# A Perceiver kernel with a moved table load and separate buffers for the last attention group

**Profile.** The page is one execution under the profiler, slowest core; times in us unless marked ns, Lnnn a source line. Parts: engine busy times, 40 slices in busy tenths (PEclk is TensorE's granted clock), DMA queues, the critical chain, the costliest instruction groups (busy, mean ns, idle before and its releaser), DMA issues.

```text
span 231.3 us, 4173 instructions
## 1 busy us (share of the span) xinstructions
PE 220.9 (96%) x1547; PEld 193.1 (83%) x1547; DVE 143.0 (62%) x343; ACT 142.3 (62%) x259; POOL 124.1 (54%) x82
## 2 busy tenths in 40 slices
PE   8999979999999999889989999989999999999994
PEld 7757858888888887779879999864789999999993
DVE  2246646666666667536995776434343759887783
ACT  5157677777777775636776555555316847777570
POOL 1139858889998888730799930300000544555550
PEclk9999999999999999999999999999999999999999
DMA  6999999999999704999980000000000686960000
GB/s 187 368 425 421 411 418 420 419 413 419 417 418 417 310 8 143 418 422 422 412 364 9 1 3 0 3 0 0 1 3 0 195 347 231 414 268 1 3 0 23
DMA packets 8532, 52.94 MB, mean 229 GB/s; under 512 B 953, under 2 KB 1218, under 8 KB 6466
## 3 DMA queue, kind: packets, MB, share of 16 engines
q1 hardware_dynamic: 8514, 52.69, 56.8%
HBM read 52.56 MB, written 0.13 MB: 228 GB/s over the span
## 4 chain that ended last, share of the span: by engine, by line
PE 74%; DVE 10%; DMA 7%; ACT 4%; issue 2%; POOL 2%; ACTq 1%; DVEq 0%; POOLq 0%
PE psum L474 26%; PE psum L554 11%; PE psum L808 8%; DMA late_sb<-in_ctx_T 7%; PE psum L469 6%; PE psum L530 5%; PE psum L465 3%; PE psum L688 3%; PE psum L701 3%; DVE work L1237 2%; POOL ctx_lo L382 2%; PE psum L731 2%; PE psum L572 1%; DVE ring L1304 1%; PE psum L759 1%
## 5 line engine op out<-in xcount | busy, mean ns | idle before, releaser
L382 POOL TENSOR_TENSOR ctx_lo<-ring,ctx_hi 128x1792 fp32r<-128x1792 f32 x13 | 52.6, 4045 | 14.1 <-ACT ctx_hi L874 14.1
L457 POOL TENSOR_TENSOR h_lo<-ring,h_hi 128x512 fp32r<-128x512 f32 x16 | 24.7, 1546 | 54.5 <-ACT h_hi L1072 48.4
L474 PE MATMUL psum<-late_sb,work 128*128 128x448 f32 x68 | 27.9, 542 | 0.7 <-DMA late_sb<-in_ctx_T 0.7
L474 PE MATMUL psum<-xT,late_sb 128*128 128x128 f32 x224 | 26.4, 276 | 0.1
L474 PEld LDWEIGHTS psum<-xT,late_sb 128*128 128x128 f32 x224 | 25.6, 192 | 0.3 <-DVE xT L1418 0.3
L881 ACT ACTIVATE probsT_hi<-psum 128x512 fp32r<-128x512 f32 (+1 forms) x28 | 13.7, 541 | 19.4 <-PE psum L469 18.1
L874 ACT ACTIVATE ctx_hi<-ring 128x1792 fp32r<-128x1792 f32 x13 | 22.1, 1701 | 3.5 <-DMA ring<-in_ctx 3.5
L1132 DVE TENSOR_REDUCE smalls<-psum 128x1 f32<-128x896 f32 x14 | 15.3, 1092 | 14.3 <-PE psum L530 9.1
L1156 DVE TENSOR_TENSOR probsT_lo<-psum,probsT_hi 128x512 fp32r<-128x512 f32 (+1 forms) x28 | 16.2, 619 | 8.5 <-ACT probsT_hi L881 8.4
L474 PEld LDWEIGHTS psum<-late_sb,work 128*128 128x128 f32 x68 | 11.9, 190 | 9.1 <-issue 8.7
L469 PE MATMUL psum<-early_sb,work 128*128 128x128 f32 x122 | 17.1, 274 | 0.2 <-ACT work L1026 0.2
(11 more groups left out here) (265 smaller groups left out, 492.4 us busy)
## 6 DMA issues: line engine op xcount, KB each, us to landing
late_sb<-in_ctx_T SPq DMA_DIRECT2D x14, 896.0 KB, 14.0
ring<-in_ctx SPq DMA_DIRECT2D x14, 896.0 KB, 13.2
late_sb<-in_late SPq DMA_DIRECT2D x10, 825.0 KB, 10.8
late_sb<-in_experts SPq DMA_DIRECT2D x8, 1024.0 KB, 10.3
late_slots<-in_experts SPq DMA_DIRECT2D x8, 1024.0 KB, 12.3
early_sb<-in_early SPq DMA_DIRECT2D x1, 512.0 KB, 3.8
early_sb<-in_early SPq DMA_DIRECT2D x1, 465.0 KB, 17.9
work<-in_levels SPq DMA_DIRECT2D x1, 416.0 KB, 20.2
```

What stands on the lines that cost most here:

```text
L382: nc.gpsimd.tensor_tensor(ctxNv[1][:, r % 2], ring[:, r], ctxNv[0][:, r % 2], ALU.subtract).then_inc(s["ctx_lo"], 1)
L457: nc.gpsimd.tensor_tensor(hT[1][:, e % 2, at, :], h32[:, at, :], hT[0][:, e % 2, at, :], ALU.subtract).then_inc(s["h_lo_done"], 1)
L474: last = nc.tensor.matmul(o, lhs(c), rhs(c), start=(c == 0), stop=(c == n - 1))
```

**Starting point.**

| what | value |
| --- | --- |
| time, median of 3 runs | 231.6 us (231.24 to 232.49) |
| profiled execution: its own time, its span | 233.11 us, 231.3 us |
| TensorE busy | 220.9 us (96%) |
| DVE, ACT, GpSimd busy | 143.0, 142.3, 124.1 us |
| granted TensorE clock | full speed over the whole span |
| rate of all DMA from 12 to 75 us | 411 to 425 GB/s in every slice |
| DMA busy from 81 to 87 us | 0 tenths |
| one context load (ctx or its transpose) | 896 KB, x14 each |
| tables: in_early (last part), in_levels | 465 KB, 416 KB |
| one late weight part | 825 KB, x10 |
| one expert load | 1024 KB, x16 |

**Task.**

```python
def xattn(query, ref, Wq, bq, Wk, bk, Wv, bv):   # query 128 x 256, ref 12544 x 256
    Q = query @ Wq + bq
    K = ref @ Wk + bk
    V = ref @ Wv + bv
    scores = jnp.einsum('bqh,bkh->bqk', Q, K)
    attn = jax.nn.softmax(scores, axis=-1) * norm_fact
    return jnp.einsum('bqk,bkh->bqh', attn, V)

x = x + xattn(_layernorm(x), ctx_1024, ...)
x = x + attn(_layernorm(x), ...)    # gated delta rule, 8 experts of width 128
x = x + ffn(_layernorm(x), ...)     # 8 experts of width 1024
```

**Modification.** The tables are issued behind the context loads of group 7, and the first five late weight parts behind those of groups 8 to 12, one each. After the scores, two experts are loaded first, and the other late weights only once the whole PV work is done. The last group gets its own probability tile and its own split tiles (in free slots of the ring and in the buffers of the split transposed context), its transposes go to banks 0 and 1 and stand before the PV block of group 12 instead of inside it, and ACT and DVE take their work in another order.

```diff
--- before.py
+++ after.py
@@ -62,6 +62,7 @@
 EXPERT_N = DC * FF + FC * D
 LATE_PARTS = 10
 FIRST_PARTS = 5
+TABLES_AT = 3
 W_SLOTS = 2
 PART_N = -(-LATE_USED // LATE_PARTS)
 LATE_N = PART_N * LATE_PARTS
@@ -88,6 +89,9 @@
         with ExitStack() as overlay:
             w2_hi, h_hi = [overlay.enter_context(nc.sbuf_tensor(name, [P, cols], F32R)) for name, cols in
                            (("w2_hi", 2 * FC * D), ("h_hi", 2 * FF))]
+        with ExitStack() as overlay:
+            overlay.enter_context(nc.sbuf_tensor("other_groups", [P, 3 * GT * D], F32))
+            PT_last = [overlay.enter_context(nc.sbuf_tensor(f"probsT_last_{part}", [P, GK], F32R)) for part in ("hi", "lo")]
         R1 = sb("ring", RING * GT * D)
 
 
@@ -150,6 +154,9 @@
         ctxNv = [part[:, :].rearrange("p (b t d) -> p b t d", b=2, d=D) for part in ctxN]
         Tv = [part[:, :].rearrange("p (b c k) -> p b c k", b=2, c=DC) for part in T_parts]
         probsT = [part[:, :].rearrange("p (t q) -> p t q", q=T) for part in PT]
+        probs_last = R1[:, 2 * GT * D:2 * GT * D + GK]
+        probsT_last = [part[:, :].rearrange("p (t q) -> p t q", q=T) for part in PT_last]
+        ctx_last = [part[:, :].rearrange("p (t d) -> p t d", d=D) for part in T_parts]
 
         AW = R1[:, 0:2048].rearrange("p (h a t) -> p h a t", h=HV, a=2)
         DT = R1[:, 2048:3072].rearrange("p (h t) -> p h t", h=HV)
@@ -332,23 +339,25 @@
                 group_T(r, r)
                 group(r - 1, r - 1)
             group(RING - 1, RING - 1)
-            early_part(2, "tables_in")
-            sp.dma_start(level_sb, levels).then_inc(s["tables_in"], 16)
-
             next_T(0, 0)
             for i in range(NG - RING):
                 if i + 1 < NG - RING:
                     next_T(i + 1, (i + 1) % RING)
                 next_N(i, i % RING)
-                if i % 2 == 0:
-                    part(i // 2, "late_in")
+                if i == TABLES_AT:
+                    early_part(2, "tables_in")
+                    sp.dma_start(level_sb, levels).then_inc(s["tables_in"], 16)
+                if TABLES_AT < i <= TABLES_AT + FIRST_PARTS:
+                    part(i - TABLES_AT - 1, "late_in")
 
             sp.wait_ge(s["scores_ready"], NG)
+            for j in range(W_SLOTS):
+                expert_w1(j)
+                expert_w2(j)
+            sp.wait_ge(s["pv_done"], NG)
             for i in range(FIRST_PARTS, LATE_PARTS):
                 part(i, "late2_in")
-            for j in range(SLOTS):
-                if j == W_SLOTS:
-                    sp.wait_ge(s["pv_done"], NG)
+            for j in range(W_SLOTS, SLOTS):
                 expert_w1(j)
                 expert_w2(j)
 
@@ -403,7 +412,7 @@
                     pool.wait_ge(s["ctx_hi"], g + 1)
                 else:
                     pool.wait_ge(s["last_hi"], 1)
-                nc.gpsimd.tensor_tensor(ctxNv[1][:, g % 2, at], ring[:, g % RING, at], ctxNv[0][:, g % 2, at], ALU.subtract).then_inc(s["ctx_lo"], 1)
+                nc.gpsimd.tensor_tensor(ctx_last[1][:, at], ring[:, g % RING, at], ctx_last[0][:, at], ALU.subtract).then_inc(s["ctx_lo"], 1)
 
             pool.wait_ge(s["pv_done"], NG)
             pool.wait_ge(s["early_in"], 16)
@@ -531,30 +540,29 @@
                                                 start=(i == 0), stop=(i == len(terms) - 1))
                 last.then_inc(s["scores_ready"], 1)
 
-            def probs_transposes(g, first=False):
+            def probs_transposes(g, first=False, last=False):
                 pe.wait_ge(s["exp_done"], g + 1)
-                if not first:
+                if not first and not last:
                     pe.wait_ge(s["probsT_lo"], g * 2)
+                held = probs_last if last else probs
                 for q, tiles in ((0, range(0, 4)), (1, range(4, 7))):
-                    transposes([(bank[4 + q][:, (t % 4) * P:(t % 4 + 1) * P], probs[:, t * P:(t + 1) * P]) for t in tiles],
+                    o = bank[q if last else 4 + q]
+                    transposes([(o[:, (t % 4) * P:(t % 4 + 1) * P], held[:, t * P:(t + 1) * P]) for t in tiles],
                                s["probs_transposed"])
 
-            def attend(g, r, first=0, end=3 * GT):
-
-                if first == 0:
-                    pe.wait_ge(s["acc_done"], g + 1)
-                    pe.wait_ge(s["ctx_lo"], g + 1)
+            def attend(g, r):
+
+                pe.wait_ge(s["acc_done"], g + 1)
+                pe.wait_ge(s["ctx_lo"], g + 1)
                 terms = [(t, a, b) for tiles in (range(4), range(4, GT)) for a, b in ((0, 0), (0, 1), (1, 0)) for t in tiles]
-                for i in range(first, end):
-                    t, a, b = terms[i]
+                for i, (t, a, b) in enumerate(terms):
                     if t % 4 == 0 and (a, b) == (0, 0):
                         pe.wait_ge(s["probsT_hi"], g * 2 + t // 4 + 1)
                     if t % 4 == 0 and a == 1:
                         pe.wait_ge(s["probsT_lo"], g * 2 + t // 4 + 1)
                     last = nc.tensor.matmul(bank[6 + r % 2][:, 0:D], probsT[a][:, t, :], ctxNv[b][:, r % 2, t, :],
                                             start=(i == 0), stop=(i == len(terms) - 1))
-                if end == 3 * GT:
-                    last.then_inc(s["pv_done"], 1)
+                last.then_inc(s["pv_done"], 1)
 
             def attend_last(g, r):
 
@@ -569,7 +577,7 @@
                                 pe.wait_ge(s["probsT_lo"] if a == 1 else s["probsT_hi"], g * 2 + t // 4 + 1)
                             if (t, a, b) == (4, 0, 0):
                                 pe.wait_ge(s["last_hi"], 1)
-                        last = nc.tensor.matmul(bank[6 + r % 2][:, 0:D], probsT[a][:, t, :], ctxNv[b][:, r % 2, t, :],
+                        last = nc.tensor.matmul(bank[6 + r % 2][:, 0:D], probsT_last[a][:, t, :], ctx_last[b][:, t, :],
                                                 start=((t, a, b) == (0, 0, 0)), stop=((t, a, b) == (GT - 1, 0, 1)))
                 last.then_inc(s["pv_done"], 1)
 
@@ -586,9 +594,8 @@
                 scores(g + 2, (g + 2) % RING, 16 * ((g + 2) // RING + 1))
                 attend(g, g % RING)
                 probs_transposes(g + 1)
-            attend(NG - 2, (NG - 2) % RING, end=18)
-            probs_transposes(NG - 1)
-            attend(NG - 2, (NG - 2) % RING, first=18)
+            probs_transposes(NG - 1, last=True)
+            attend(NG - 2, (NG - 2) % RING)
             attend_last(NG - 1, (NG - 1) % RING)
 
             pe.wait_ge(s["tables_in"], 16)
@@ -903,13 +910,22 @@
                 probs_hi_parts(g + 1)
                 ctx_hi_parts(g + 2, (g + 2) % RING, 16 * ((g + 2) // RING + 1))
             exps(NG - 2, (NG - 2) % RING)
-            probs_hi_parts(NG - 2)
             g, at = NG - 1, slice(0, 4)
             act.wait_ge(ctx_in[g % RING], 16 * (g // RING + 1))
-            act.wait_ge(s["pv_done"], g - 1)
-            nc.scalar.activation(ctxNv[0][:, g % 2, at], ring[:, g % RING, at], ACT.Copy).then_inc(s["ctx_hi"], 1)
-            exps(NG - 1, (NG - 1) % RING)
-            probs_hi_parts(NG - 1)
+            act.wait_ge(s["scores_ready"], NG)
+            nc.scalar.activation(ctx_last[0][:, at], ring[:, g % RING, at], ACT.Copy).then_inc(s["ctx_hi"], 1)
+            b, r = g % 2, g % RING
+            act.wait_ge(s["max_ready"], g + 1)
+            nc.scalar.activation(probs_last.rearrange("p (z k) -> p z k", z=2), psum[:, 2 * b:2 * b + 2, 0:HALF], ACT.Exp,
+                                 bias=s_("nb", b, b + 1), accum_out=s_("rowsum", b, b + 1)).then_inc(s["exp_done"], 1)
+            probs_hi_parts(NG - 2)
+            act.wait_ge(s["acc_done"], g + 1)
+            nc.scalar.activation(s_("al", b, b + 1), s_("M", (r + 1) % RING, (r + 1) % RING + 1), ACT.Exp, scale=-1.0,
+                                 bias=s_("M", r, r + 1)).then_inc(s["alpha_done"], 1)
+            for q, tiles in ((0, 4), (1, 3)):
+                act.wait_ge(s["probs_transposed"], g * 2 + (q + 1))
+                nc.scalar.activation(probsT_last[0][:, 4 * q:4 * q + tiles, :], bank[q][:, 0:tiles * P].rearrange("p (t q) -> p t q", q=T),
+                                     ACT.Copy).then_inc(s["probsT_hi"], 1)
 
             for c in range(DC):
                 act.wait_ge(s["o_T"], c + 1)
@@ -1177,16 +1193,18 @@
             ctxT_lo_rest(g + 2, (g + 2) % RING)
             maxima(g + 2, (g + 2) % RING)
             sums(g + 1, (g + 1) % 2)
-            accumulate(g, g % 2)
             at = slice(4, GT)
             dve.wait_ge(ctx_in[(NG - 1) % RING], 16 * ((NG - 1) // RING + 1))
-            dve.wait_ge(s["pv_done"], g + 1)
-            V.tensor_copy(ctxNv[0][:, (NG - 1) % 2, at], ring[:, (NG - 1) % RING, at]).then_inc(s["last_hi"], 1)
+            V.tensor_copy(ctx_last[0][:, at], ring[:, (NG - 1) % RING, at]).then_inc(s["last_hi"], 1)
+            accumulate(g, g % 2)
             probs_lo_parts(g + 1)
             g = NG - 1
             sums(g, g % 2)
```

(5 more changed lines are left out.)

**After the run.** The edit saved 1.0% of the run time.

| | before | after |
| --- | --- | --- |
| time, median of 20 runs | 231.82 us | 229.62 us |
| lowest and highest run | 231.10, 233.56 us | 229.26, 231.62 us |
| profiled execution: its own time, its span | 233.11, 231.3 us | 229.84, 228.1 us |

The ratio is 0.990, 95% interval 0.988 to 0.992: 1.9 to 2.8 us faster. The two profiled executions lie 3.27 us apart, more than the upper end of that. The one of before took 1.3 us more than the median of its kernel, and the runs of before spread over 2.5 us. After the change 18 of 20 runs lie between 229.26 and 230.02 us.

A forecast was written before the change was run, and what follows sets the result against it. The prediction took TensorE to bound the attention loop, one group each 6.09 us. From 231.6 us it subtracted 1.5 us for the front and 1.5 us for the end of the attention, giving 228.6 us, between 227.5 and 230.3.

The forecast's parts named there:

- the front: PV blocks of groups 1 and 2 start 7.79 us apart instead of 6.09, 1.7 us lost; 1.5 us counted as won.
- the end of the attention: TensorE's waits before the PV blocks of groups 12 and 13 go: 1.3 us, perhaps 1.6, taken as 1.5.
- The cause at the front: Tables of 465 + 416 KB, about 2.1 us, queue ahead of group 4's transposed context; behind group 7 they no longer do.
- two waits: TensorE idles 0.51 us before group 12's PV block and 0.78 us before group 13's; both were to go.
- the first wait: TensorE's 0.51 us before group 12's PV block, to be filled by the seven transposes of group 13.
- the second: TensorE's 0.78 us before group 13's PV block, to go as its probabilities are split while group 12 is attended.
- The strongest way to the other side: From group 8, rounds of 6.4 us transfer against 6.09 us TensorE: five wait, kernel about 233 us; slower 0.03.

**Why the prediction was right about the places and too high at the front.**

The prediction gave 228.6 us, in a range of 227.5 to 230.3, from two gains of 1.5 us each. The kernel took 229.62 us against 231.82: 2.2 us of gain where 3.0 were forecast, inside the range and 1.0 us above the forecast.

**The main cause of the measured gain** is twofold. The larger share is the end of the attention: with a tile and banks of its own for the last group, and the late weights issued later, the time from the start of group 11's PV block to the end of the kernel fell from 144.31 to 142.72 us, 1.6 us, the same to within 0.05 us in seven profiled executions, with and without the change. The tile and the later weights were not run apart; the trace puts 1.45 of the 1.6 us at the last two groups, where the tile acts. The smaller share is the front: with the tables no longer ahead of the transposed context of group 4, the stall before group 2's PV block is gone, worth 0.95 us (0.6 to 1.6) in the median when done alone. Another run of both together measured 2.3 us.

**The cause at the front was named rightly.** The prediction said that 881 KB of tables stood in the queue ahead of the load that TensorE waits for. With only the tables moved, and the late weights left where they were, the kernel took 231.27 us against 232.14, and groups 1 and 2 stood 6.11 us apart, the pace of all other rounds. The load came even earlier than predicted: ACT could begin to split it at 27.09 us in the changed kernel, with no wait, where the prediction had it landing near 28.3.

**The size at the front was the mis-sized term.** The prediction took a stall of 1.7 us from one profile, and counted 1.5 us of it as won in the median. A second profile of the same unchanged kernel had a stall of 0.35 us, and one of the kernel with the new end and the old front had 0.66. The profiled execution of before took 233.11 us against a median of 231.6 in the runs then known (231.8 in the twenty later ones), and that excess of 1.3 to 1.5 us was in plain sight: the second profile, 1.26 us shorter, has a stall shorter by 1.35. A stall on a load that arrives just too late varies with each arrival (here ACT, which makes the high part of it, could start at 30.4 us in one execution and at 29.19 in the other; the reason for the difference is not shown). The stall less the excess would have been 0.2 to 0.4 us, and the measured 0.95 lies above that: the excess shows that 1.7 us was too much for the median, but does not give its size.

**The end was sized rightly, in part by luck.** The prediction counted two waits, 0.51 and 0.78 us, guessed 1.3 to 1.6 us and took 1.5. From group 12's PV block to the transposes of O the kernel went from 7.62 to 6.17 us, 1.45. The mechanism was the one named, but the parts are others: the first wait was filled with transposes that take 0.76 us, not 0.51, the second gave its 0.78, a new wait took 0.35 back, and 0.26 came from rows that stand closer. A further 0.14 us, which was in no sum, came in the first mixture of experts, where four DVE products that TensorE waits for took 1.12 us instead of 1.26; why is not shown. The new wait of 0.35 us, inside the block of group 12, was not foreseen. DVE's copy of half the last context group was moved ahead and took 2.29 us instead of 1.12; it held up the low parts that TensorE needed. With the copy behind them the wait went and the time from group 11's block to the end fell by another 0.27 us, from 142.73 to 142.46.

**The strongest way to the other side did not come.** The prediction feared that the queue would fall behind from group 8 on, in rounds that carry 2.68 MB, 6.4 us of transfer. Timeline of the changed kernel, TensorE, first PV products of groups 4 to 11: the late parts are issued in rounds 4 to 8, and the loads of groups 8 to 12 beside them are used up to round 11:

```profile
44.57 0.64 PE L563 MATMUL psum<-ctx_hi,probsT_hi 128*128 128x256 f32 x4
...
50.61 0.63 PE L563 MATMUL psum<-ctx_hi,probsT_hi 128*128 128x256 f32 x4
...
56.72 0.63 PE L563 MATMUL psum<-ctx_hi,probsT_hi 128*128 128x256 f32 x4
...
62.74 0.64 PE L563 MATMUL psum<-ctx_hi,probsT_hi 128*128 128x256 f32 x4
...
68.85 0.63 PE L563 MATMUL psum<-ctx_hi,probsT_hi 128*128 128x256 f32 x4
...
74.93 0.63 PE L563 MATMUL psum<-ctx_hi,probsT_hi 128*128 128x256 f32 x4
...
81.03 0.64 PE L563 MATMUL psum<-ctx_hi,probsT_hi 128*128 128x256 f32 x4
...
87.11 0.63 PE L563 MATMUL psum<-ctx_hi,probsT_hi 128*128 128x256 f32 x4
```

The distances are 6.02 to 6.11 us, with no bracket: a round of 6.4 us against 6.07 would cost the queue 0.3 us a round (an estimate), and by then the loads are far enough ahead for no wait to show. The order of the late weights and experts behind the attention costs nothing that shows either: no wait of TensorE for a load appears in this trace.

**What stays open.** The scatter of the arrivals was seen, not explained. Three executions of the changed kernel, and two of variants with the tables moved, took 1.8 to 2.0 us more than their median. In the one that was profiled TensorE as a whole ran slowly until about 10 us: the first projections took 2.08 and 1.66 us instead of 1.16 each, and four small matmuls that wait for no load 0.69 us instead of 0.45. The profile gives the granted clock as full there, so it does not say why, and whether the other four long executions have this cause is not shown.

**What to carry to other kernels.**

Before a gap in one profile goes into a sum, compare the profiled execution's own time with the median: here it took 1.3 us more, and that excess sat in a gap that hung on a load arriving just too late. The gap was 1.7 us in one profile and 0.35 in another, and removing it was worth 0.95 in the median: such a gap is priced from several profiles, or well below what one shows. Gaps that hang on the order of instructions repeated here from profile to profile, the end of the attention within 0.05 us. To price one, compare the starts of rows on both sides of it rather than add up brackets: the bracket of 0.51 us made room for 0.76 us of work. Take the time from some fixed instruction late in the loop to the end as a measure: it showed 0.27 us where medians of 6 or 7 runs could not.

**What the runs showed of the hardware.**

DVE's copy of 128 x 768 values from SBUF to SBUF made no headway while a GpSimd subtraction that had started earlier was running. It took 1.12 us in the kernel before, 2.29 in the changed one and 1.69 with the copy placed behind the low parts, and in each it ended 0.41 or 0.42 us after GpSimd's instruction, as it did in the other five profiles. DVE's subtraction of the low parts, which has one operand in PSUM, took 1.14 to 1.16 us beside GpSimd or not. The Trainium skill, "SBUF — State Buffer", section "SBUF: two separate sides", states it for GpSimd and a DVE instruction that runs in a mode with two ports or has two inputs in SBUF: the port pair that they share is an "exclusive lock", "not a bandwidth split"; the one that starts first holds it for its whole instruction, and the other blocks. The traces agree with that rule; no row names the mode of the copy. By it the 0.41 us would be the copy's own work, an estimate, as no profile has the copy without GpSimd beside it. Starting the copy earlier was no gain, since GpSimd was already at work: it only made DVE's queue stand.
